# Last tile's pair products in two passes, with features reordered, nine tables picked and short rows in two chunks

### What is the reference?

```python
e = jnp.stack([tbl_0[ids[:, 0]], ..., tbl_25[ids[:, 25]]], axis=1)      # 512 x 26 x 128
combined = jnp.concatenate([dense[:, None, :], e], axis=1)              # 27 features of 128
interactions = jnp.einsum('bfd,bgd->bfg', combined, combined)
z = jnp.concatenate([dense, interactions[:, iu0, iu1]], axis=1)         # upper triangle, 351 pairs
h = jnp.concatenate([z, dense], axis=1)                                 # 512 x 607
h = jnp.maximum(h @ W_top1 + b_top1, 0.0)                               # 512
h = jnp.maximum(h @ W_top2 + b_top2, 0.0)                               # 256
y = h @ W_top3                                                          # 1
```

### What does the change do?

- Nine tables are picked instead of ten, the ninth alone (width 1), so 17 are gathered instead of 16. The picked tables now come first in the order of features and the gathered ones behind them.
- The groups of gathered features per tile become 1, 4, 4, 4, 4, in the last tile 1, 4, 4, 4, 2, 2.
- The last tile's products go in two passes: the first takes the first 19 features for chunks 0 and 1 of `gram` and the short rows, the second the last eight features (columns 19 to 26) for chunks 2 and 3.
- The short rows live in two chunks instead of three and are moved by five DMAs of SyncE in each tile.
- The dense features arrive already transposed; TensorE no longer turns them.
- The dummy matmuls of the last tile go; two groups of four stand before the turns 15 and 16.
- The order of TensorE, VectorE and ScalarE is laid out anew, and the last tile's layer 1 takes its chunks in the order dense, 0, 1, 2, 3.

```diff
-NPICK = 10
+NPICK = 9
-WARM_COPIES = 9
-WARM_MOVES = 5
+WARM_GROUP = 4
+LATE_CHUNKS = 2
...
     for t in range(TILES):
-        cuts = list(range(0, NT, TG)) + [NT]
+        cuts = list(range(NT % TG, NT + 1, TG))
         if t == TILES - 1:
             cuts.insert(-1, NT - TG // 2)
-        GROUPS += [(t, a, b) for a, b in zip(cuts, cuts[1:])]
+        GROUPS += [(t, a, b) for a, b in zip([0] + cuts, cuts)]
+    LATE = NF - LATE_CHUNKS * NQ
+    LAST_GROUP = [max(g for g, group in enumerate(GROUPS) if group[0] == t) for t in range(TILES)]
+    PASSES = [(t, 0, NF, NF - 1, LAST_GROUP[t], range(PC)) for t in range(TILES - 1)]
+    EARLY_GROUP = next(g for g, (t, a, b) in enumerate(GROUPS) if t == TILES - 1 and 1 + NP + b == LATE)
+    PASSES += [(TILES - 1, 0, LATE, LATE, EARLY_GROUP, range(PC - LATE_CHUNKS)),
+               (TILES - 1, LATE, NF, NF - 1, LAST_GROUP[-1], range(PC - LATE_CHUNKS, PC))]
...
-        TURN_AFTER = {1: 1, 2: 2, 3: 3, 4: 4, 5: 5, 7: 6, 8: 7, 9: 8}
+        TURN_AFTER = {1: (1, 2), 2: (3,), 3: (4,), 4: (5,), 5: (6,), 6: (7,), 7: (8,), 9: (9,)}
...
             for t in range(TILES):
-                move_short(sp, t, SP_MOVES[t], short_in[t % 2])
+                sp.wait_ge(gram_dve, 2 * PARTS * (t + 1))
+                sp.wait_ge(gram_act, 2 * PARTS * (t + 1))
+                for q in range(NQ):
+                    sp.dma_start(gram[Q * q + SPARE:Q * (q + 1), t % 2, 0:2].rearrange("p c b -> p (c b)"),
+                                 side[:, t % 2, 2 + 2 * q:4 + 2 * q].rearrange("p c b -> p (c b)")
+                                 ).then_inc(short_in[t % 2], 16)
+                sp.dma_start(gram[SPARE_2:SPARE_2 + 2, t % 2, 0:2].rearrange("p c b -> p (c b)"),
+                             side[0:2, t % 2, 0:2].rearrange("p c b -> p (c b)")).then_inc(short_in[t % 2], 16)
...
-        def spread(copy, t, part, j, signal):
+        def spread(copy, n, part, j, signal):
+            t, lo, hi, rows_of, group, chunks = PASSES[n]
             s0 = Q * j + PART * part
...
             for q in range(NQ):
-                copy(gram[Q * q:Q * q + NF - 1, t % 2, :, s0:s0 + PART], block_j[:, G0 + q::NQ])
-            last = copy(side[:, t % 2, :, s0:s0 + PART], block_j[0:MOVED, 1:1 + MOVED])
+                last = copy(gram[Q * q:Q * q + rows_of, t % 2, chunks.start:chunks.stop, s0:s0 + PART],
+                            block_j[:, G0 + NQ * chunks.start + q:G0 + NQ * chunks.stop:NQ])
+            if lo == 0:
+                last = copy(side[:, t % 2, :, s0:s0 + PART], block_j[0:MOVED, 1:1 + MOVED])
...
-            def products(t, part, first=0, end=PART):
+            def products(n, first, end):
+                t, lo, hi, rows_of, group, chunks = PASSES[n]
+                if first == 0:
+                    pe.wait_ge(xt_act, act_copies(group + 1))
+                    if dve_copies(group + 1):
+                        pe.wait_ge(xt_dve, dve_copies(group + 1))
...
                     for j in range(NQ):
-                        fields = xt[:, t, j, PART * part + s]
-                        last = pe.matmul(ps_part(t, part)[Q * j:Q * j + NF - 1, s * NF:(s + 1) * NF],
-                                         fields[:, 0:NF - 1], fields, start=True, stop=True)
+                        fields = xt[:, t, j, s]
+                        last = pe.matmul(ps_g[Q * j:Q * j + rows_of, (n + 1) % 2, part,
+                                              s % PART * NF + lo:s % PART * NF + hi],
+                                         fields[:, 0:rows_of], fields[:, lo:hi], start=True, stop=True)
...
-            products(2, 0)
-            layer1(2, 0, 1)
-            products(2, 1)
-            layer2(1)
-            turn(13)
-            layer1(2, 1, 2)
-            layer3(1)
-            turn(14)
-            layer1(2, 2, PC + 1)
-            turn(15)
-            turn(16)
+            layer2(1)
+            layer3(1)
+            warm(WARM_GROUP)
+            turn(15)
+            warm(WARM_GROUP)
+            turn(16)
+            products(2, 0, 16)
+            layer1(2, -1, 0)
+            products(2, 16, 32)
+            turn(17)
+            layer1(2, 0, 1)
+            turn(18)
+            products(3, 0, 16)
+            layer1(2, 1, 2)
+            products(3, 16, 32)
+            layer1(2, 2, PC)
+            turn(19)
             layer2(2)
-            turn(17)
-            products(3, 0)
-            layer1(3, 0, 1)
+            turn(20)
             layer3(2)
-            products(3, 1)
-            warm(WARM_COPIES)
-            layer1(3, 1, 2)
-            warm(WARM_MOVES)
-            layer1(3, 2, PC + 1)
+            layer1(3, -1, 0)
+            turn(21)
+            products(4, 0, 32)
+            layer1(3, 0, PC)
             layer2(3)
             layer3(3)
```

More of the change, by code:

```diff
@@ L33, in pair_layout, with dlrm_tower @@
     spare = Q - moved
-    assert moved <= NQ * (PAIR_CHUNKS - 1) and first + NQ * (PAIR_CHUNKS - 1) - 1 <= spare and nf < Q
-    return first, moved, spare
+    spare_2 = spare - 4
+    assert moved <= 2 + 2 * NQ and first + NQ + NQ - 1 <= spare and first + NQ <= spare_2 + 1 and nf < Q
+    return first, moved, spare, spare_2
 def moved_slot(m):
-    return (m - 1) % (PAIR_CHUNKS - 1), (m - 1) // (PAIR_CHUNKS - 1)
-def dlrm_tower(nc, dense, ids, picked_ids, tables, picked, w1_pairs, w1_dense, w2, b2, w3, out):
-    B, D = dense.shape
+    if m <= 2:
+        return m - 1, 0, True
+    return (m - 3) % 2, (m - 3) // 2, False
+def dlrm_tower(nc, dense_by_dim, ids, picked_ids, tables, picked, w1_pairs, w1_dense, w2, b2, w3, out):
+    D, B = dense_by_dim.shape
     NT = len(tables)
     NP = len(picked)
+    assert NP % 2 == 1
     NF = 1 + NT + NP
@@ L187, in kept, with landed @@
             return sum(n < 2 * k + 2 for n in by)
+        def landed(u):
+            return sum(2 * 16 * WIDTH[UNITS[v][0]] for v in range(u % RAW, u + 1, RAW))
         def unit_end(u):
@@ L192, in unit_end, with tables_of, part_of @@
             return FIRST_CHUNK[k] + end
[L194 to L203, removed]
+        def tables_of(k):
+            return range(2 * k, 2 * k + WIDTH[k])
+        def part_of(tile, u):
+            k, first, end = UNITS[u]
+            if WIDTH[k] == 2:
+                return tile[:, :, 0:end - first]
+            return tile.rearrange("p (o i) c d -> p o (i c) d", o=1)[:, :, 0:end - first]
         @block.sync
@@ L215, in load_unit @@
                     sp.wait_ge(lo_ready, u - RAW + 1)
-                for i in range(2):
-                    src = picked[2 * k + i].rearrange("(p c) d -> p c d", c=KCS[k])
+                for i, n in enumerate(tables_of(k)):
+                    src = picked[n].rearrange("(p c) d -> p c d", c=KCS[k])
                     for a, b in ((0, SPLIT), (SPLIT, KP)):
-                        sp.dma_start(table[a:b, u % RAW, i, 0:end - first],
+                        sp.dma_start(part_of(table[:, u % RAW], u)[a:b, i],
                                      src[a:b, first:end]).then_inc(table_in[u % RAW], 16)
@@ L391, in hi @@
                 k, first, end = UNITS[u]
-                n = end - first
-                act.wait_ge(table_in[u % RAW], 64 * (u // RAW + 1))
+                act.wait_ge(table_in[u % RAW], landed(u))
                 if u >= SPLIT_SLOTS:
                     act.wait_ge(chunk_used, unit_end(u - SPLIT_SLOTS))
-                act.copy(table_hi[:, u % SPLIT_SLOTS, :, 0:n], table[:, u % RAW, :, 0:n]).then_inc(hi_ready, 1)
-            def picked_to_xt(k):
+                act.copy(part_of(table_hi[:, u % SPLIT_SLOTS], u), part_of(table[:, u % RAW], u)).then_inc(hi_ready, 1)
@@ L400, in picked_to_xt @@
+            def picked_to_xt(k, parts=((0, TILES),)):
                 act.wait_ge(chunk_used, FIRST_CHUNK[k + 1])
[L401 to L412, removed]
+                for a, b in parts:
+                    for n in tables_of(k):
+                        last = act.copy(xt[:, a:b, :, :, 1 + n],
+                                        ps_g[:, k % 2, n - 2 * k, a * P:b * P].rearrange("p (t j s) -> p t j s",
+                                                                                        t=b - a, j=NQ))
+                    last.then_inc(picked_ready, 1)
@@ L414, in to_xt, with spread_part @@
             def to_xt(step):
                 t, a, b = GROUPS[step - 1]
-                act.wait_ge(transposed, step + 1)
-                act.copy(xt[:, t, :, :, 1 + a:1 + b].rearrange("p j s f -> p f j s"),
+                act.wait_ge(transposed, step)
+                act.copy(xt[:, t, :, :, 1 + NP + a:1 + NP + b].rearrange("p j s f -> p f j s"),
                          ps_t[:, step % 2, 0:b - a].rearrange("p f (j s) -> p f j s", j=NQ)).then_inc(xt_act, 1)
[L420 to L424, removed]
+            def spread_part(n, part):
+                act.wait_ge(gram_done, PARTS * n + part + 1)
+                if n in (2, 3) and part == 0:
+                    act.wait_ge(h1_done, n - 1)
@@ L425, in spread_part @@
```

(92 more changed lines are left out.)

208 lines of the change are left out of this document (87 added, 121 removed).

### Where does the old version spend its time?

How to read it: one execution, slowest core, us unless ns; L and a number is a source line. 1 busy time by engine, 2 the same in 40 slices (tenths; PEclk the granted TensorE clock), 3 DMA queues, 4 the chain that set the end, 5 groups by cost and what they waited for, 6 DMA issues and landing times.

```text
span 115.2 us, 3725 instructions
## 1 busy us (share of the span) xinstructions
PE 103.3 (90%) x1586; PEld 87.3 (76%) x1586; DVE 70.5 (61%) x148; ACT 63.4 (55%) x144; POOL 66.2 (57%) x73
## 2 busy tenths in 40 slices
PE   4999999999999989999897698999595997978893
PEld 4757677888878859998786487988584896977790
DVE  2299999999999999940779465000856032762011
ACT  4483338998939829552769366242753542762020
POOL 3787767777777777777777677777772000001000
PEclk9999999999999999999999999999999999999999
DMA  1889999967457994222222213212222000000000
GB/s 26 261 226 263 255 248 232 231 152 221 127 162 162 360 344 132 51 63 51 54 65 60 69 46 78 58 47 68 51 51 58 5 6 0 6 6 13 5 0 4
DMA packets 8094, 12.43 MB, mean 108 GB/s; under 512 B 2341, under 2 KB 3775, under 8 KB 8078
## 3 DMA queue, kind: packets, MB, share of 16 engines
q1 hardware_dynamic: 5958, 7.97, 26.1%
q0 software_dynamic: 2080, 4.20, 14.2%
q10 hardware_dynamic: 40, 0.03, 0.1%
HBM read 11.98 MB, written 0.00 MB: 104 GB/s over the span
## 4 chain that ended last, share of the span: by engine, by line
PE 41%; POOL 22%; issue 11%; DMA 9%; ACT 7%; DVE 4%; ACTq 1%; SPq 1%
POOL rows L258 22%; PE ps_g L629 10%; PE ps L661 9%; DMA rows<-tbl,ids_sb 6%; PE ps_g L576 5%; PE ps_g L578 4%; PE ps_g L661 4%; PE ps L678 3%; PE ps_t L606 3%; DVE gram L291 3%; ACT gram L291 3%; PE ps_g L678 2%; DMA gram<-side 2%; PE ps L691 2%; DMA ids_sb<-ids 1%
## 5 line engine op out<-in xcount | busy, mean ns | idle before, releaser
L258 POOL DMA_INDIRECT rows<-tbl,ids_sb x64 | 64.7, 1011 | 20.7 <-issue 19.2
L309 DVE TENSOR_SCALAR masks<-pick_ids,row_no 125x1024 fp32r<-125x1024 f32 x42 | 29.7, 764 | 0.1
L291 DVE COPY gram<-ps_g 26x64 f32<-26x64 f32 x64 | 13.9, 216 | 21.8 <-PE ps_g L629 20.9
L563 PE MATMUL ps_g<-masks,table_hi 125*128 125x512 f32 x56 | 22.4, 400 | 0.1
L565 PE MATMUL ps_g<-masks,table_lo 125*128 125x512 f32 x56 | 21.9, 391 | 0.0
L291 ACT COPY gram<-ps_g 26x64 f32<-26x64 f32 x64 | 13.1, 204 | 11.0 <-PE ps_g L629 10.2
L629 PE MATMUL ps_g<-xt 128*26 128x27 f32 x1024 | 14.0, 192 | 4.6 <-issue 4.1
L396 ACT CAST table_hi<-table 125x1024 fp32r<-125x1024 f32 (+1 forms) x11 | 11.2, 1022 | 11.3 <-DMA table<-tbl 6.3
L629 PEld LDWEIGHTS ps_g<-xt 128*26 128x26 f32 x1024 | 11.5, 103 | 7.5 <-issue 6.2
L417 ACT COPY xt<-ps_t 128x512 f32<-128x512 f32 (+1 forms) x12 | 14.4, 1202 | 3.9 <-PE ps_t L606 3.8
L318 DVE TENSOR_TENSOR table_lo<-table,table_hi 125x1024 fp32r<-125x1024 f32 (+1 forms) x11 | 12.7, 1159 | 0.2 <-ACT table_hi L396 0.2
(11 more groups left out here) (56 smaller groups left out, 110.7 us busy)
## 6 DMA issues: line engine op xcount, KB each, us to landing
table<-tbl SPq DMA_DIRECT2D x20, 224.0 KB
rows<-tbl,ids_sb POOLq DMA_INDIRECT x64, 2.9
w_sb<-w_pairs SPq DMA_DIRECT2D x1, 1024.0 KB, 8.9
table<-tbl SPq DMA_DIRECT2D x20, 26.0 KB
h<-w_dense SPq DMA_DIRECT2D x1, 512.0 KB, 4.7
w_sb<-w SPq DMA_DIRECT2D x1, 512.0 KB, 9.7
dense_sb<-dense SPq DMA_DIRECT2D x1, 256.0 KB, 5.3
table<-tbl SPq DMA_DIRECT2D x2, 112.0 KB
```

Of the source, the lines that this page charges most:

```text
L258: pool.indirect_dma_start(out=rows[:, g % RING, f - a, :], out_offset=None, in_=tables[f], in_offset=bass.IndirectOffsetOnAxis(ap=ids_sb[: ...
L291: copy(gram[Q * q:Q * q + NF - 1, t % 2, :, s0:s0 + PART], block_j[:, G0 + q::NQ])
L309: dve.tensor_scalar(masks[:, w % MASKS], pick_ids[:, 2 * k:2 * k + 2], row_no[:, w:w + 1], None, ALU.is_equal).then_inc(masks_ready, 1)
L563: pe.matmul(ps, table_hi[:, u % SPLIT_SLOTS, i, c - first], masks[:, w % MASKS, i], start=(c == 0), stop=False)
```

### How long did it take before?

| | before |
|---|---|
| time, median of 3 | 116.86 us (116.53 to 117.06) |
| time of the profiled execution | 116.98 us |
| its span | 115.2 us |
| TensorE busy (matmul) | 103.3 us, 90% |
| VectorE, ScalarE, GpSimd busy | 70.5, 63.4, 66.2 us |
| granted TensorE clock | 1.00 |

### Did it help?

Change in run time: +9.4%.

The changed kernel took 127.75 us (median of 4, 127.08 to 128.50), against 116.96 us before: a ratio of 1.094, 95% interval 1.086 to 1.102. It is slower, where about 111 us and faster was forecast. The profiled execution took 127.68 us with a span of 126.1 us.

A forecast was written before the change was run, and what follows sets the result against it. Bound by GpSimd's gathers, with TensorE behind, then a serial tail: last turn's end 96.8 + tail 12.8 = span 109.6, plus 1.8 gives about 111 us. Predicted 111.0 us, range 108.8 to 113.8; faster 0.90, within 0.5% 0.03, slower 0.07.

The forecast's parts named there:

- the gathers: GpSimd issues 68 gathers, not 64, adding 5.0 us; the last ends near 92.1 us and lands about 2 us later.
- the tail: From the last turn's end to the kernel's end: 12.8 us against 18.8 before.
- The step that failed: End of TensorE's last turn: 96.8 us, where gathers alone would let it end at 94.4.
- the layers and the dense chunk ahead of it: Layers 2 and 3 of tile 2 and the dense chunk, before the last turn, move its end from 94.4 to 96.8 us.
- The picks that were to free 4.8 us: TensorE loses the worth of 40 half-width picks, 0.12 us each, 4.8 us.
- the copy with its gap: Start of the tail: the last copy to xt, 0.7 us.
- the products: In the tail, behind the last copy to xt: about 2.6 us, going by count of matmuls, not their eight columns.
- the stall in them: In the tail's products: a stall of 0.7 us, like the one at 100.9 us before.
- four chunks of layer 1: In the tail, after the products: 3.9 us, the smaller copies running during the first two chunks.
- the rest: End of the tail, from layer 2 on: keeps its 4.9 us (110.3 to 115.2 before).
- The rival in the prediction: TensorE, waiting for later gathers, gets half clock: 17 us of work after 92 takes 10 more, near 120; slower 0.07.

### Why was the prediction wrong?

**The main cause.** The changed kernel lost its time in TensorE's own row of work and waits ahead of the last turn, not in the gathers and not in the tail. TensorE ended that turn at 110.0 us instead of 96.4, 13.6 us later, and the tail behind it became only 2.7 us shorter (16.1 against 18.8): together 10.9 us of span. From the first products to the last turn the matmuls were busy 8.9 us longer and idle 7.0 us longer, over a stretch that began 2.2 us earlier. By the traces, the work newly put ahead of the last turn's end is 8.2 us: a first pass of the last tile's products (2.9), eight dummy matmuls (2.2), more turns (1.4), and a dense chunk and a layer 3 that used to run in the tail (1.7). The same layer 1 chunks took 15.0 us instead of 12.1, most of it through half clock (12.6 in an execution at a clock of 1.00), and the new order let TensorE wait 4.8 us for copies and 2.2 us for a spread. What went away was 2.8 us of picks. Moving layers 2 and 3 of tile 1 back behind tile 2's products, one copy of ScalarE forward and dropping the eight dummies brought the last turn to 105.0 us and the time from 127.75 to 122.64 us, 5.1 us of the 10.8. Dropping the dummies was the larger part of it, 3.6 us (126.26 to 122.64); the two layers moved and the copy together gave 1.5 us, 0.9 of it the copy.

**What stays open.** The other 5.7 us were not given back by any run that does all of the kernel's work. The largest difference left lies between the start of tile 2's products and the last turn's end, 25.3 us in that run against 17.6 before: TensorE is busy 5.9 us longer there and idle 1.8 us longer. The last tile's first pass (3.4 us), layer 3 of tile 2 (0.6) and the last tile's dense chunk (1.1) now stand ahead of the last turn. Leaving out almost all matmuls of that first pass gave only 1.3 us, since a wait of 2.0 us for the moves of tile 2 took its place. Layer 3, its result's copy and the dense chunk were not tried singly, so what each costs there is read from the trace and not shown by a run.

**The step that failed: when TensorE gets to the last turn.** The prediction put the last turn's end at 96.8 us and it was 110.0. It took the last turn from the gathers, 92.1 us and 2.3 us more for landing and turning, and added 2.4 us for the layers and the dense chunk ahead of it. It named the work that TensorE would lose and gain, but never added up TensorE's own row of work and waits, though it said that TensorE was behind. The gathers were as forecast (68, the last ending at 91.9 us against 92.1), but the last turn ended 18.0 us behind the last gather's end and not 4.7. The sum was to be had from the trace of before: from the end of tile 0's products (57.8 us) to the end of the last turn TensorE took 38.6 us, though the gathers were already over at 87.1. A chain that runs 9 us behind its gathers is not paced by the last of them.

**The picks that were to free 4.8 us.** The prediction counted half-width picks at 0.12 us each as time won. Tile 0's products began only 2.2 us earlier, behind a new wait of 1.6 us for the copy of the picked features, and tile 1's ended 0.7 us earlier (66.4 against 67.1). In the kernel before, the last picks stood between pieces of tile 0's products. With 20 half-width picks from ahead of and between these pieces left out of the kernel before it took 120.9 us, against 117.8 for the whole kernel beside it: 229 product records ran in a row, then TensorE stalled for 1.72 us on the issue of its instructions, that is, with nothing else that it waited for in the profile. So in the middle of rows of products the picks' time was not to be had; what the other picks were worth was not measured.

**The tail.** That the tail gets shorter was right, its size was not: 16.1 us against 12.8 forecast. Term by term: the copy with its gap 0.81 us (forecast 0.7), the products 1.48 + 1.10 us (2.6, so they do go by count and not by their eight columns), the stall in them 2.30 us (0.7), four chunks of layer 1 5.35 us (3.9), the rest 5.1 us (4.9). The stall was sized from one of 0.66 us in a row of products that a chunk of dense features and layer 3 broke up. It does not come from the eight columns: with the last tile's products in one unbroken pass of 27 columns TensorE stalled for 2.20 us. The chunks took 5.35 us because the clock fell to 0.50 behind the stall; at 1.00 the same 32 records took 3.77 us. Undoing the two passes alone, with all else of the change kept, made it 4.7 us slower (132.5 us; 2.8 by the fastest execution of each), so two passes for the last tile do pay, and the rest of the change costs more than they bring.

**The clock.** The rival in the prediction, half clock from idle stretches and a time near 120 us, named a real effect: the mean granted clock fell from 1.00 to 0.917. It was a minor part of the loss. Dummies in the idle stretches brought the clock to 0.971 and the time down by 1.3 us. With a copy moved earlier and dummies behind three later turns the time was 125.6 us, 2.1 us less; its one execution at a clock of 1.00 throughout took 124.0 us, still 7.1 us above the kernel before. In the products of tile 1 the same 128 records took 2.84 us at full clock and 2.83 us at half: what the clock gave, the issue of instructions took.

**Why each repair gave back so little.** Several limits lie close together. With ScalarE's copy moved earlier, TensorE's wait of 3.5 us for it shrank to 1.15 and the time fell by 0.9 us, with a new issue stall of 1.4 us. With most of the products of tile 1's second part left out, TensorE waited 2.2 us for the short rows' moves instead and ran the next three chunks in 5.49 us at half clock and not in 2.94.

### What carries over to other kernels?

Before a change is credited with a shorter tail, add up the busiest engine's own row of work and waits until the tail begins, with all that the change puts there; if that engine already runs behind its inputs, new work, moved layers and dummies all push the tail back. Work that stands between rows of tiny matmuls may cost nothing where TensorE would wait there for its instructions, and its removal may then bring nothing either. Dummies belong in real waits only: taking out eight of them, 2.1 us of matmuls where TensorE was already late, brought 3.6 us here.

### What did the runs show of the hardware?

The long issue stalls of TensorE stand at fixed places of its instruction stream. In the second pass of the last tile a stall of 2.0 to 2.5 us came in all eight runs that have this pass. It came behind this many product records, in the changed kernel, with 16 dummy records fewer ahead, and with 26 dummy records more ahead. The three lines are from the timelines of those three runs:

```profile
110.77 1.48 PE L601 MATMUL ps_g<-xt 128*26 128x8 f32 x144 [0.81 <-issue]
```

```profile
105.84 1.50 PE L601 MATMUL ps_g<-xt 128*26 128x8 f32 x160 [0.80 <-issue]
```

```profile
108.31 2.45 PE L605 MATMUL ps_g<-xt 128*26 128x8 f32 x246 [0.35 <-issue]
```

144 + 16 = 160, and 144 - 26 + 128 = 246. With 120 product records fewer ahead than in the last of them it came behind 238, which is 246 + 120 - 128. So the places are 128 matmul records apart, each with its weight load: 256 instructions. Not every place has a stall: in the third line the one 128 records earlier, behind 118, passed without one. The page's row of the instruction queue counts 14 packets in 0.23 MB for the changed kernel, 16 KB each, against 12 before:

```profile
q8 instruction: 14, 0.23, 0.7%
```

The Trainium skill, "Runtime: NRT & Kernel Launch", section "Instruction fetch mechanics", says that instructions come in blocks of 16 KiB, which are 256 instructions, and that crossing into the next is "mostly hidden". This case agrees with the size. It does not agree that it is hidden where TensorE goes through a block of small matmuls quickly: 144 such records ran in 1.48 us, and the stall behind them was 2.30 us. In the execution whose clock was 1.00 throughout it was 2.53 us.

The DMA records of the traces fit this. In the changed kernel one of the 16 KB transfers of the instruction queue ran from 112.13 to 113.29 us, the stall from 112.25 to 114.55 us. In none of the eleven traces did two such transfers of this queue start less than 3.3 us apart, while 128 records of products ran in about 1.3 us when nothing held them. The difference of 2.0 us is an estimate of the stall for each 128 records in a long row, from these two figures; the one in the changed kernel was 2.30.
